# One product of ones for a pair of key tiles, added up by GpSimd

## The edit

GpSimd adds the two 128x512 tiles of exponentials of each step into a slot of a new ring `prob_pair` of eight slots, and the product of ones takes that sum: 192 products in place of 384, all four of a number M in quarter 2, none in quarter 3. The ring `prob_T` has six slots in place of eight; a slot is free once the values of its step and the pair's add are done. The read of the denominators by ScalarE and the epilogue of the last group move one step ahead. The SBUF scratch for GpSimd's DMAs is set to 4096 bytes.

```diff
-PROBS = 8
+PROBS = 6
+PAIRS_OF_PROBS = 8
+SUMS_AT = 2
-DEN_AT, OUT_READ_AT = 3, 1
+DEN_AT, OUT_READ_AT = 2, 1
-OUT_LAST_AT = 3
+OUT_LAST_AT = 2
...
+            def pair_probs(N):
+                pool.wait_ge(probs_ready, 2 * N + 2)
+                if N >= PAIRS_OF_PROBS:
+                    pool.wait_ge(sums_done, (N - PAIRS_OF_PROBS) // GH + 1)
+                of = prob_T[:, N % PROBS, :, :]
+                pool.tensor_tensor(prob_pair[:, N % PAIRS_OF_PROBS, :], of[:, 0, :], of[:, 1, :], ALU.add).then_inc(paired, 1)
...
                     if g < NG - 1:
                         front(g + 1, n)
+                    pair_probs(STEPS * g + n)
...
-            def sums(M, j):
+            def sums(M):
                 kp = M % KP
-                t = 2 * kp + j
-                if t == 0 and M:
+                pe.wait_ge(paired, GH * (M + 1))
+                if kp == 0 and M:
                     pe.wait_ge(den_read, M // KP)
                 for r in range(GH):
-                    mm = nc.tensor.matmul(DEN[r * HD:(r + 1) * HD, :], ones32[:, :], prob_T[:, (GH * M + r) % PROBS, j, :],
-                                          start=(t == 0), stop=(t == NT - 1), skip_group_check=True)
-                if j == 1:
-                    mm.then_inc(sums_done, 1)
+                    mm = nc.tensor.matmul(DEN[r * HD:(r + 1) * HD, :], ones32[:, :], prob_pair[:, (GH * M + r) % PAIRS_OF_PROBS, :],
+                                          start=(kp == 0), stop=(kp == KP - 1), skip_group_check=True)
+                mm.then_inc(sums_done, 1)
...
-                    if M:
-                        (values, sums)[quarter // 2](M - 1, quarter % 2)
+                    if M and quarter < 2:
+                        values(M - 1, quarter)
+                    elif M and quarter == SUMS_AT:
+                        sums(M - 1)
...
-                        act.wait_ge(sums_done, (N - PROBS) // GH + 1)
+                        act.wait_ge(pv_done, (N - PROBS) // GH + 1)
+                        act.wait_ge(paired, N - PROBS + 1)
...
-    nc = bacc.Bacc("TRN2", target_bir_lowering=False, num_devices=1)
+    nc = bacc.Bacc("TRN2", target_bir_lowering=False, num_devices=1, dynamic_dma_scratch_size=4096)
```

More of the change, by code:

```diff
@@ L230, in metaformer_block @@
         den = sa("den", [P, HALF])
+        prob_pair = sa("prob_pair", [P, PAIRS_OF_PROBS, HALF])
         start = ExitStack()
@@ L340, in metaformer_block @@
         sums_done, den_read = sem("sums_done"), sem("den_read")
+        paired = sem("paired")
         heads_done = sem("heads_done")
@@ L982, in _ @@
                 values(2 * KP * NG - 1, j)
-            for j in range(2):
-                sums(2 * KP * NG - 1, j)
+            sums(2 * KP * NG - 1)
             def ranks():
```

## The program it belongs to

```python
attn = jnp.einsum('bqc,bkc->bqk', qf * scale, kf)
attn = attn.reshape(B * nh, H, W, H, W) + rel_h[:, :, :, :, None] + rel_w[:, :, :, None, :]
attn = jax.nn.softmax(attn.reshape(B * nh, H * W, H * W), axis=-1)
o = attn @ vf
```

## Baseline

| | before |
|---|---|
| median of 3 runs | 860.29 us (857.73 to 861.61) |
| profiled execution, own time / span | 858.36 us / 856.8 us |
| mean granted TensorE clock | 0.939 |
| TensorE products busy | 737.5 us |
| VectorE busy | 544.1 us |
| ScalarE busy | 399.9 us |
| GpSimd busy | 97.6 us |
| 192 exponentials of ScalarE (L1312) | 104.4 us, 598 ns each |
| 384 products with v (L908) | 53.1 us busy |
| 384 products with ones (L920) | 51.5 us busy |

### Its profile

How to read it: one execution, slowest core, us unless ns; L and a number is a source line. 1 busy time by engine, 2 the same in 40 slices (tenths; PEclk the granted TensorE clock), 3 DMA queues, 4 the chain that set the end, 5 groups by cost and what they waited for, 6 DMA issues and landing times. The chain is left out here.

```text
span 856.8 us, 12067 instructions
## 1 busy us (share of the span) xinstructions
PE 737.5 (86%) x4528; PEld 423.9 (49%) x4528; DVE 544.1 (64%) x778; ACT 399.9 (47%) x683; POOL 97.6 (11%) x106
## 2 busy tenths in 40 slices
PE   4682878887899985989998899999979999999995
PEld 3361324434333352423323345545768788787862
DVE  5678988859866678897324456455154655646484
ACT  3257225666446557535673523123053646455460
POOL 2413120110020001050100100030000000000004
PEclk9887699997999989999999999999999999999998
DMA  4112000041000022200720000092098999999945
GB/s 113 17 57 68 29 0 1 1 125 29 1 0 2 0 76 50 102 1 1 273 96 1 1 9 2 1 337 87 10 353 304 383 343 373 354 354 371 352 160 156
DMA packets 61100, 106.89 MB, mean 125 GB/s; under 512 B 8884, under 2 KB 53440, under 8 KB 61056
## 3 DMA queue, kind: packets, MB, share of 16 engines
q1 hardware_dynamic: 59040, 100.21, 33.8%
q0 software_dynamic: 2016, 6.10, 2.1%
HBM read 92.43 MB, written 13.86 MB: 124 GB/s over the span
## 5 line engine op out<-in xcount | busy, mean ns | idle before, releaser
L1312 ACT ACTIVATE prob_T<-S 128x512 f32<-128x512 f32 x192 | 104.4, 598 | 103.0 <-PE S L891 102.7
L1522 DVE TENSOR_REDUCE row_max<-AUX 128x1 f32<-128x512 f32 x192 | 122.7, 684 | 36.8 <-PE AUX L867 36.3
L1546 DVE SCALAR_TENSOR_TENSOR w_lo<-stage,w_hi 128x1536 f16<-128x1536 f32 x48 | 84.2, 1753 | 93.3 <-ACT w_hi L1284 93.3
L1284 ACT ACTIVATE w_hi<-stage 128x1536 f16<-128x1536 f32 x48 | 71.6, 1491 | 101.4 <-DMA stage<-in_L_ffn_W 97.5
L1437 DVE SCALAR_TENSOR_TENSOR conv<-image,taps,conv 128x1024 f32<-128x1024 f32 x72 | 98.6, 1371 | 11.1 <-ACT conv L1197 8.9
L891 PE MATMUL S<-stack_q,stack_k 128*128 128x512 f16 x384 | 100.5, 384 | 2.1 <-ACT prob_T L1312 2.1
L867 PE MATMUL AUX<-stack_k,stack_q 128*128 128x512 f16 x192 | 69.8, 414 | 21.9 <-DVE row_max L1522 13.3
L1080 PE MATMUL S<-sx_T,w 128*128 128x128 f32 x576 | 69.2, 283 | 6.0 <-ACT sx_T L1359 6.0
L1080 PEld LDWEIGHTS S<-sx_T,w 128*128 128x128 f32 x576 | 67.6, 198 | 8.6 <-ACT sx_T L1359 8.6
L891 PEld LDWEIGHTS S<-stack_q,stack_k 128*128 128x128 f16 x384 | 33.3, 98 | 77.4 <-ACT prob_T L1312 28.2
L1001 PE MATMUL DEN<-w_hi,hh 128*128 128x384 f16 x204 | 67.3, 330 | 3.4 <-DVE logits L1596 2.3
(11 more groups left out here) (240 smaller groups left out, 1105.0 us busy)
## 6 DMA issues: line engine op xcount, KB each, us to landing
w<-in_L_ffn_W SPq DMA_DIRECT2D x48, 768.0 KB, 6.7
stage<-in_L_ffn_W SPq DMA_DIRECT2D x48, 768.0 KB, 10.9
rel_rows<-rel_or_w SPq DMA_DIRECT2D x12, 392.0 KB, 2.5
rel_or_w<-rel_rows SPq DMA_DIRECT2D x24, 128.0 KB, 3.2
b_s<-in_L_ffn_b SPq DMA_DIRECT2D x16, 192.0 KB, 9.2
slot_in<-bp_row SPq DMA_DIRECT2D x15, 192.0 KB, 7.8
normed_or_o<-slot_in SPq DMA_DIRECT2D x15, 192.0 KB, 10.0
slot_out<-normed_or_o POOLq DMA_DIRECT2D x14, 192.0 KB, 5.6
```

The costliest lines, as they stand in the source:

```text
L1284: nc.scalar.activation(w2_hi[buf][:, j, :], stage[:, j, :], ACT.Copy, scale=W_SCALE).then_inc(w2_hi_split, 1)
L1312: nc.scalar.activation(prob_T[:, N % PROBS, j, :], S[:, u % SB, :], ACT.Exp).then_inc(probs_ready, 1)
L1522: nc.vector.tensor_reduce(row_max[:, r, t, h:h + 1], AUX[b][:, :], AX.X, ALU.max).then_inc(aux_done[b], 1)
L1546: nc.vector.scalar_tensor_tensor(to, src, W_SCALE, high, ALU.mult, ALU.subtract).then_inc(signal, 1)
```

## Expected

It took TensorE to bound about half the attention stretch, and VectorE's row maxima with TensorE the other half; gains of 11 and 4 us, together 15, gave 845 us, with 834 to 858 us 8 times in 10.

## Measured

New time over old: 1.0137, so slower.

The changed kernel takes 871.28 us (median of 4 runs, 870.65 to 872.32) beside 859.61 us for the kernel before on the same chip (median of 4 runs): ratio 1.0137, 95% interval 1.011 to 1.0163. It is 12 us slower. The profiled execution has a span of 869.1 us; the one before had 856.8 us.

A forecast was written before the change was run, and what follows sets the result against it.

The forecast's parts named there:

- The products of ones fall by 25.7 us of TensorE time: Attention stretch, some 330 us: products of ones take 51.5 us; one product per pair of key tiles halves that, 25.7 us go.
- Of this 15 us reach the end, 85% where TensorE is full and a third elsewhere: Attention: 85% of 12.9 us (11 us) where TensorE is full, a third of 12.9 us (4 us) where VectorE's row maxima share.
- The adds are 1.2 us each, off the path, inside the slack: GpSimd in attention: 96 adds, 115 us in all; pairs delayed 3 to 8 us, mostly inside a slack of two steps.
- VectorE stretched while GpSimd adds: 23 us: VectorE beside GpSimd's adds: 20% of 115 us, 23 us against a gain of 15; slower by over 0.5% had chance 0.09.
- the sum that gives 845 us: Whole kernel: the central forecast, with 15 us of gain from the halved products of ones reaching the end.
- this remark's 868 us: Whole kernel: the end time if VectorE's stretching costs 23 us against the gain of 15, near 868 us.
- The rings cost nothing new: Attention: values free the ring of six one step before the seventh exponential asks, as sums freed the ring of eight.
- the smaller DMA scratch little: Gathers at the end: the smaller scratch could stretch them; given a small share, no size in us.

## Review

### Why the prediction was wrong

The main cause of the slower kernel is that GpSimd's 96 adds hold up VectorE. With each add cut to one column and all else of the change kept, the kernel took 828.8 us; with the full adds 871.3 us. The adds cost 42.5 us, the rest of the change gives 30.2 us, and 12 us of loss are left. With constant fills in their place, which keep GpSimd busy for 101 us but read nothing, it took 836.7 us: some 34 of the 42 us hang on the adds' reading and some 8 us on the rest, GpSimd's occupation and what its fills themselves cost VectorE (3.7 us more busy time than with one-column adds). The split is rough, as 96 undisturbed adds are 122 us. And with the adds put into the kernel before, their results read by nobody and all 384 products kept, it took 881.0 us in place of 859.0.

Point by point:

- *The products of ones fall by 25.7 us of TensorE time.* Right in size: 21.2 us less busy time in the changed kernel, 31.5 us less (737.5 to 706.0) with the adds cut to one column.
- *Of this 15 us reach the end, 85% where TensorE is full and a third elsewhere.* Under-sized by half: without the adds' cost 30.2 us reached it, 26 of them ahead of the expert part, about the whole of the products' 25.7. Both shares were too low: the first parts of the two groups gave 0.7 and 8.2 us, the second halves and the third group together 19.0 us. In the first part of the second group VectorE's work was unchanged (57.5 and 56.9 us busy), and its idle time fell from 15.2 to 7.6 us; 4.8 us of that was the wait for the denominators, which is gone there. In the kernel before VectorE waited 23.4 us in the attention for the denominators that ScalarE copies; with one-column adds 13.2 us, since the last sums of a query half, and the copy behind them, come a step earlier. The prediction priced busy time and not this wait. How much the earlier copy is worth was not tested alone, nor what the clock gives (0.91 to 0.95 behind the last exponentials).
- *The adds are 1.2 us each, off the path, inside the slack.* Their length was right (1.27 us alone), and the slack held nearly everywhere: TensorE's products waited for a pair once, 2.0 us, and its weight loads 4.4 us. The fills in place of the adds show that lateness is a matter of at most some 8 us.
- *VectorE stretched while GpSimd adds: 23 us, named as the strongest way to a slower kernel, with a chance of 0.09 for slower.* This is the step that failed: the sum that gives 845 us puts this cost at nothing, and the side remark prices it at 20% of the adds' time. Measured, a meeting costs VectorE mostly 0.9 to 1.0 us of a 1.27 us add, for operations of very different length (0.19 to 1.2 us, 1.28 to 2.18 us), 36 us of busy time in all, and the kernel 42.5 us; and 20 of the meetings fell on root operations of 0.19 us, because the adds pile up behind GpSimd's gain product and are let go together exactly when VectorE starts its chain of small operations. When the adds were held back until that chain was over, they met the convolutions in its place and the kernel took 871.9 us, the same. That this remark's 868 us lies near the measured 871 is luck: it set 23 us against 15, where 42.5 us stand against 30.2, both terms about half of what they are.
- *The rings cost nothing new and the smaller DMA scratch little.* Nothing speaks against it: with one-column adds both were in place, and the kernel was 30 us faster. In the changed kernel ScalarE waited 2.0 us for adds to free a slot, and the expert part took 299 us in place of 301.

The sign could have been read in the kernel before. VectorE's TENSOR_SCALAR on 32 columns took 1.80 us beside GpSimd's 2.37 us gain product and 0.18 us away from it. Plainer still are the convolution steps, which read two tensors from SBUF as the root operations do. First eight of them with GpSimd idle, then eight others early in the kernel, and the three GpSimd operations that ran beside those:

```profile
143.51 10.52 DVE L1437 SCALAR_TENSOR_TENSOR conv<-image,taps,conv 128x1024 f32<-128x1024 f32 x8
75.25 16.70 DVE L1437 SCALAR_TENSOR_TENSOR conv<-image,taps,conv 128x1024 f32<-128x1024 f32 x8
76.32 2.20 POOL L385 TENSOR_TENSOR ts_k<-cent,ts_k 128x1024 f16<-128x1024 f32 x1 [6.91 <-ACT ts_k L1159]
83.17 6.39 POOL L385 TENSOR_TENSOR ts_q<-rel_or_w,ts_q 128x1024 f16<-128x1024 f32 x2 [4.65 <-ACT ts_q L1159]
```

8.6 us of GpSimd's work made VectorE's 6.2 us longer, 72% of it and not 20%. That was the price of a meeting, and it stood in the kernel before.

The same rule stands in the Trainium skill, "SBUF — State Buffer", section "SBUF: two separate sides": VectorE and GpSimd arbitrate for one pair of SBUF ports, taken by a VectorE operation with two SBUF inputs (only against a GpSimd operation that reads SBUF) or in a two-port mode, and "the other fully blocks". The traces agree in kind: two-input operations wait beside adds (0.19 to 1.2 us) and not beside fills (0.19 us), the one-input TENSOR_SCALAR waits beside both (1.19 and 0.55 us), and reductions and reciprocals beside neither. They differ in degree: a convolution and an add that follow each other take 2.2 us a pair, where 1.28 and 1.27 us one after the other would be 2.55, and beside one long GpSimd operation on few columns a two-input operation did not wait (last section); there the measurement decides.

The two effects do not simply add up. The adds cost 22 us beside the old products (858.95 to 881.02) and 42.5 us beside the halved ones; halving is worth 30.2 us without adds and 9.7 us with them (881.0 to 871.3). The likely reason, not tested apart, is that the longer of TensorE and VectorE sets a stretch, so that relieving TensorE gives less where VectorE is loaded. The kernels with and without halving also differ in the ring and in when the denominators are read.

### What to carry to other kernels

In this kernel work moved to an idle GpSimd was not free for VectorE. Before moving some, look in the trace at VectorE's operations on SBUF that already run beside a GpSimd operation and compare them with the same ones run alone, and price every meeting by that difference (here three quarters of the length of the GpSimd operation, however short VectorE's own was). Many small VectorE operations in a dependent chain were the worst partner: 20 of them took 20 of the 36 us. Where VectorE mostly reads PSUM or reduces, as in the second halves of the first two groups here, the same adds cost 0.1 to 0.2 us a stretch of 60 us.

### What the runs showed of the hardware

- VectorE beside a GpSimd add of 128x512 f32 from SBUF: TENSOR_TENSOR and SCALAR_TENSOR_TENSOR on 32 columns 1.2 us (0.19 alone), convolution step on 1024 columns 2.18 us (1.28), TENSOR_SCALAR on 32 columns 1.19 us (0.18). Beside a convolution step the add itself goes from 1.27 to 2.2 us; beside the root operations it keeps its length. Unchanged beside it: TENSOR_REDUCE from PSUM, 0.68 us, and RECIPROCAL on 256 columns, 1.75 us. From the tile of row maxima and the group of reciprocals in the kernel after:

```profile
L1538 DVE TENSOR_REDUCE row_max<-AUX x133: 673/681/693, 139.5 to 422.4; 128x1 f32<-128x512 f32 x133
```

```profile
L1505 DVE RECIPROCAL den<-den 128x256 f32<-128x256 f32 x12 | 21.0, 1749 | 15.5 <-ACT den L1290 15.3
```

  The three numbers of the first row are the shortest, the median and the longest of 133 reductions, of which some 40% run beside an add: 673 to 693 ns, no spread to speak of.
- A GpSimd fill of 128x512 f32 (0.53 us) leaves VectorE's two-input operations alone and lengthens TENSOR_SCALAR on 32 columns from 0.18 to 0.55 us.
- Not every GpSimd operation that reads SBUF holds VectorE up. In the kernel before, a two-input VectorE operation on 512 columns ran beside one of two GpSimd operations on 16 columns, 3.0 us each, and took the 0.68 us that it takes alone (how far GpSimd's span holds its reads, no run shows):

```profile
374.47 6.14 POOL L636 TENSOR_TENSOR head_rstd<-head_var,neg_half 128x16 f32<-128x16 f32 x2 [47.81 <-DVE head_var L1450]
378.41 0.68 DVE L1494 TENSOR_TENSOR normed_or_o<-o_raw,q_T 128x512 f32<-128x512 f32 x1
```

- A GpSimd add of one column still takes 0.285 us on the mean (26.8 us for 96).
